# Sinkhorn's column sums: over the tiles on VectorE first, then over the tokens on TensorE

## The edit

A new step `tile_sums` on VectorE adds the gates over the eight tiles into `col`. The step `sums` is then a product of ones with `col`, of 48 columns for group 0 and 16 for group 1 in place of 384 and 128, and VectorE takes the reciprocal of the result straight from PSUM. The reduction from PSUM and the reciprocal over SBUF go. An iteration has five steps in the plan where it had four, spread over the same stretch of slots.

```diff
--- before.py
+++ after.py
@@ -142,7 +142,7 @@
         return d - self.duos_per_expert[g] if e else None
 
     def sinkhorn(self, g, first=0, stop=SINKHORN_ITERS):
-        return [(kind, g, it) for it in range(first, stop) for kind in ("sums", "col_scale", "row_sums", "row_scale")]
+        return [(kind, g, it) for it in range(first, stop) for kind in ("tile_sums", "sums", "col_scale", "row_sums", "row_scale")]
 
     def selection(self, g):
         return [("rank", g)] + [("top", g, r, k) for r in range(M // 8) for k in range(3)] + [("lists", g), ("choose", g)]
@@ -166,7 +166,8 @@
         "bound": 0.3}
 
 BANKLESS = {"store_stats", "store_rows", "front_stats", "front_rows", "x_stats", "xn", "x_sum", "resid", "head_stats",
-            "head_scale", "square", "bound_rows", "col_scale", "row_sums", "row_scale", "top", "pick", "put"}
+            "head_scale", "square", "bound_rows", "tile_sums", "col_scale", "row_sums", "row_scale",
+            "top", "pick", "put"}
 
 
 def bank_uses(slots):
@@ -710,6 +711,10 @@
     def group_gates(g):
 
         return gates[:, routing.groups[g][0]:routing.groups[g][1]]
+
+    def of(g, m):
+
+        return m[:, routing.groups[g][0]:routing.groups[g][1]]
 
     def gates_by_tile(g):
 
@@ -953,15 +958,9 @@
                     last = pe.transpose(ps[0:1, 0:P], bound[:, 0:1], ident[:, :])
                 elif kind == "sums":
                     g, it = at
-                    if it:
-                        pe.wait_ge(s["scaled"], routing.scaled(g, it))
-                    elif store_of:
-                        for t in range(T - 2, T):
-                            await_read(pe, store_of[routing.groups[g][1] - 1], "gate", t)
-                    else:
-                        pe.wait_ge(s["gates_in"], 16)
-                    last = product(ps[:, 0:T * E * routing.size(g)],
-                                   [(ones[:, :], group_gates(g).rearrange("p b t e -> p (b t e)"))])
+                    pe.wait_ge(s["scaled"], routing.scaled(g, it) + 1)
+                    last = product(ps[:, 0:E * routing.size(g)],
+                                   [(ones[:, :], of(g, col).rearrange("p b e -> p (b e)"))])
                 elif kind == "rank":
                     g, = at
                     many = 2 * E * routing.size(g)
@@ -1362,16 +1361,25 @@
                     j, h = at
                     ps = await_full(dve, seg, *st)
                     read(dve.tensor_reduce(norm_max[:, seg.front, j, h:h + 1], ps[:, :], AX.X, ALU.max), seg, *st)
+                elif kind == "tile_sums":
+                    g, it = at
+                    if it:
+                        dve.wait_ge(s["scaled"], routing.scaled(g, it))
+                    elif store_of:
+                        for t in range(T - 2, T):
+                            await_read(dve, store_of[routing.groups[g][1] - 1], "gate", t)
+                    else:
+                        dve.wait_ge(s["gates_in"], 16)
+                    dve.tensor_reduce(of(g, col), group_gates(g).rearrange("p b t e -> p b e t"), AX.X, ALU.add) \
+                       .then_inc(s["scaled"], 1)
                 elif kind == "sums":
                     g, it = at
                     ps = await_full(dve, seg, *st)
-                    read(dve.tensor_reduce(of(g, col), ps[:, 0:T * E * routing.size(g)].rearrange(
-                        "p (b t e) -> p b e t", t=T, e=E), AX.X, ALU.add), seg, *st)
+                    read(dve.reciprocal(of(g, col_r).rearrange("p b e -> p (b e)"), ps[:, 0:E * routing.size(g)]),
+                         seg, *st)
                 elif kind == "col_scale":
                     g, it = at
                     await_read(dve, seg, "sums", g, it)
-                    dve.reciprocal(of(g, col_r), of(g, col)).then_inc(s["scaled"], 1)
-                    dve.wait_ge(s["scaled"], routing.scaled(g, it) + 1)
                     dve.tensor_tensor(group_gates(g), group_gates(g), of(g, col_r).unsqueeze(2).to_broadcast(
                         [P, routing.size(g), T, E]), ALU.mult).then_inc(s["scaled"], 1)
                 elif kind == "row_sums":
@@ -1464,10 +1472,6 @@
                                       ALU.is_gt).then_inc(s["shift_known"], 1)
                     dve.wait_ge(s["shift_known"], 1)
 
-            def of(g, m):
-
-                return m[:, routing.groups[g][0]:routing.groups[g][1]]
-
             def invert(blk):
 
                 dve.wait_ge(s["acc_copied"], blk + 1)
```

## The computation

```python
x = x + L0_conv(_gn(x))                    # linear attention
t = _to_tokens(x)
t = t + L1_attn(_ln_t(t))                  # softmax attention, 8 heads
t = t + L1_ffn(_ln_t(t))                   # experts

# in L1_ffn:
gate_logits = einsum('bhnd,hde->bhne', xh, gate_weight)    # (8, 1, 1024, 8)
t = log(clip(gate_logits, 1e-6))
for _ in range(8):                         # SINKHORN_ITERS
    t = t - logsumexp(t, axis=-2)          # over the 1024 tokens: the column sums
    t = t - logsumexp(t, axis=-1)          # over the 8 experts: the row sums
gates = exp(t)
vals, idx = top_k(swapaxes(gates, -1, -2), 1024 // 8)      # 128 tokens for each expert
# each expert's product with its tokens, times the gate, put back at the tokens' places
```

## Where the time went without the edit

| what | before |
|---|---|
| time, median of 3 runs | 1685.39 us (1684.38 to 1686.43) |
| the profiled execution's own time, its span | 1685.74 us, 1683.7 us |
| TensorE (PE) busy | 1405.0 us, 83% of the span |
| VectorE (DVE) busy | 1059.8 us, 63% |
| ScalarE (ACT) busy | 870.7 us, 52% |
| GpSimd (POOL) busy | 591.7 us, 35% |
| mean granted TensorE clock | 0.909 of full speed |
| chain that ended last | PE 49%, DVE 19%, issue 10%, POOL 9%, ACT 7% |

### Profiler output for the unedited kernel

How to read it: one execution, slowest core, us unless ns; L and a number is a source line. 1 busy time by engine, 2 the same in 40 slices (tenths; PEclk the granted TensorE clock), 3 DMA queues, 4 the chain that set the end, 5 groups by cost and what they waited for, 6 DMA issues and landing times.

```text
span 1683.7 us, 27948 instructions
## 1 busy us (share of the span) xinstructions
PE 1405.0 (83%) x10311; PEld 928.2 (55%) x10311; DVE 1059.8 (63%) x2037; ACT 870.7 (52%) x1251; POOL 591.7 (35%) x1142
## 2 busy tenths in 40 slices
PE   5678889889989898989898989889987978976552
PEld 3445556556656555655556565656564555555342
DVE  3326676657665767585748575767569699745731
ACT  2346566656656564656555656565655555521010
POOL 1402530552044404340344124421452033455663
PEclk8799999999989998999899989998999998977786
DMA  2042005300440035003500260017000360243442
GB/s 69 26 106 57 1 26 129 103 9 26 102 125 14 26 82 145 13 27 76 151 14 2 69 181 13 2 50 185 30 2 1 83 193 14 82 150 101 141 131 72
DMA packets 66014, 119.07 MB, mean 71 GB/s; under 512 B 10321, under 2 KB 46162, under 8 KB 65874
## 3 DMA queue, kind: packets, MB, share of 16 engines
q1 hardware_dynamic: 56640, 92.04, 20.4%
q0 software_dynamic: 8192, 25.17, 4.9%
q10 hardware_dynamic: 1042, 0.01, 0.0%
HBM read 29.11 MB, written 33.55 MB: 37 GB/s over the span
## 4 chain that ended last, share of the span: by engine, by line
PE 49%; DVE 19%; issue 10%; POOL 9%; ACT 7%; SPq 2%; another core or an unknown queue 1%; DMA 1%; ACTq 0%; POOLq 0%; DVEq 0%
PE shared L873 29%; PE acc L851 8%; PE scores L829 7%; DVE prob_sum L1489 7%; ACT probs L1123 3%; PE shared L868 2%; DVE acc_sb L1474 2%; PE acc L861 2%; ACT rows L1030 1%; POOL out_dram L1228 1%; PE acc L848 1%; DVE best_i L1406 1%; DVE bn L1249 1%; DVE work L1408 1%
## 5 line engine op out<-in xcount | busy, mean ns | idle before, releaser
L1123 ACT ACTIVATE probs<-scores 128x1024 f32<-128x1024 f32 x512 | 515.8, 1024 | 290.9 <-PE scores L829 143.6
L1489 DVE TENSOR_TENSOR prob_sum<-prob_sum,probs 128x512 f32<-128x512 f32 x640 | 425.9, 724 | 0.0
L829 PE MATMUL scores<-query_stack,key_stack 96*128 96x256 f32 x2048 | 347.0, 309 | 47.3 <-ACT probs L1123 42.9
L829 PEld LDWEIGHTS scores<-query_stack,key_stack 96*128 96x128 f32 x2048 | 280.5, 196 | 127.5 <-ACT probs L1123 79.8
L851 PE MATMUL acc<-probs,v_all 128*32 128x256 f32 x4096 | 304.6, 406 | 0.0
L1156 POOL TENSOR_TENSOR attn_T<-acc_sb 128x256 f32<-128x256 f32 x64 | 60.8, 950 | 419.1 <-DVE acc_sb L1474 406.9
L873 PE MATMUL shared<-w_sb,chan 128*128 128x512 f32 (+1 forms) x512 | 192.3, 513 | 5.0 <-DVE chan L1310 5.0
L851 PEld LDWEIGHTS acc<-probs,v_all 128*32 128x32 f32 x4096 | 118.3, 114 | 118.8 <-issue 47.3
L873 PE MATMUL shared<-chan,w1T 128*128 128x512 f32 x256 | 127.5, 623 | 9.4 <-DVE lo L1359 6.5
L873 PEld LDWEIGHTS shared<-w_sb,chan 128*128 128x128 f32 x512 | 93.2, 196 | 64.5 <-issue 58.3
L1474 DVE RECIPROCAL acc_sb<-acc_sb 128x256 f32<-128x256 f32 x64 | 111.7, 1745 | 20.2 <-ACT acc_sb L1113 19.4
(11 more groups left out here) (168 smaller groups left out, 2032.8 us busy)
## 6 DMA issues: line engine op xcount, KB each, us to landing
query_stack<-hi SPq DMA_DIRECT2D x128, 128.0 KB, 2.4
key_stack<-hi SPq DMA_DIRECT2D x128, 128.0 KB, 2.5
x_sb<-in_x_dram SPq DMA_DIRECT2D x8, 1024.0 KB, 5.9
key_stack<-lo SPq DMA_DIRECT2D x64, 128.0 KB, 2.5
query_stack<-lo SPq DMA_DIRECT2D x64, 128.0 KB, 2.5
out_dram<-resid SPq DMA_DIRECT2D x16, 512.0 KB
tokens_scratch<-resid SPq DMA_DIRECT2D x16, 512.0 KB
tokens_scratch<-rows SPq DMA_DIRECT2D x16, 512.0 KB, 3.0
```

Source lines behind the costliest of these rows:

```text
L829: last = pe.matmul(score_ps[u % 2][:, QB * r:QB * (r + 1)], key_stack[stack, HG * g + r, P * kt:P * (kt + 1)], query_stack[stack, HG * g + ...
L1123: act.activation(probs[:, u % PROBS, :], score_ps[u % 2][:, :], ACT.Exp, scale=DH ** -0.5) \
L1489: dve.tensor_tensor(total[:, part], probs[:, (u - 1) % PROBS, part] if kt == 1 else total[:, part], probs[:, u % PROBS, part], ALU.add).th ...
```

## Expected

In group 0 TensorE and VectorE could each hold up the other; the tail was a ping-pong between them. Terms: -4 (short product) + 4 (waits) + 2 (tail) = about +2 us, so 1687 us, range 1681 to 1692.

## Measured

Run time went up by 1.5%.

The change makes the kernel slower: 1711.95 us, the median of 8 runs (1708.74 to 1715.85), beside 1685.77 us of the kernel before, 10 runs beside them; ratio 1.0153 [1.0138, 1.0168], about 26 us. Measured again later beside one of the experiments it was 1712.22 against 1688.84 us, ratio 1.0132 [1.0105, 1.016].

What follows compares the result with a forecast made beforehand.

Steps and rivals of the forecast that it cites:

- About 0.5 us more for each of the eight, which gives back the 4 us: Group 0, inside attention: TensorE awaits the new reduction behind other VectorE work, about 0.5 us in each of eight iterations.
- the way to the slower side: Group 0: TensorE waits behind VectorE's probability sums, 1.3 us a pair of adds, in most iterations; 1693 us; slower, chance 0.32.
- The single wait of 0.9 us before the change: Group 0 of the kernel before: only one product waited, 0.9 us, for the scaled gates.
- The 4 us saved on the short product: Group 0: 48 columns instead of 384 take about 0.5 us from TensorE eight times, 4 us at most.
- VectorE's work hardly changes, 0.55 us: Group 0: a 0.55 us reduction over SBUF replaces the one from PSUM, so VectorE's work hardly changes.
- The tail, some +2 to +3 us: Group 1: reduction, handover and product stand on the chain, +0.7 us for about four turns, nearly +3 us, some saved.

## Afterwards

### Why the prediction was wrong

The prediction was 1687 us, no change (1681 to 1692); measured were 1711.95 us against 1685.77, ratio 1.0153 [1.0138, 1.0168], and 1712.22 against 1688.84 us when measured again, ratio 1.0132 [1.0105, 1.016].

**The main cause.** TensorE works through a fixed order, and the change puts a VectorE reduction just ahead of a product in it. During attention that reduction queues behind VectorE's other work (a reciprocal of 1.74 us, probability sums of 1.3 us a pair), and TensorE stands idle with all of the attention's products behind it. With all of the change's operations, but the reduction issued at the end of the iteration before, the kernel took 1.0019 [1.0005, 1.0032] of the time before; with the reduction moved back to just ahead of the product and nothing else changed, 1.0086 [1.0059, 1.0112]. In the stretch of the six batches' Sinkhorn iterations, from the first scaling by the column sums to the last, TensorE's waits for the column sums were 2.9 us in the one and 15.5 in the other, and the stretch took 75.8 and 85.3 us (79.8 before the change, 87.7 after it). So this place is shown to cost about 11 us, of the 23 to 26 us that the change cost; the rest is not shown to be the same thing.

**"About 0.5 us more for each of the eight, which gives back the 4 us": this step failed.** It priced TensorE's wait for the new reduction in the eight iterations of the six batches. The waits were 12.7 us in six of the eight iterations, not 4 in all, and the stretch took 7.9 us longer instead of the same. The prediction saw that the product would have to await VectorE's other work, and named it as the way to the slower side, but priced it at 1693 us. The single wait of 0.9 us before the change, which it set beside this, says little of VectorE's queue: in the iteration looked at, the gates had been ready 2.7 us before the product started.

**TensorE's clock: a term that the sum did not have.** TensorE's idle time in that stretch rose from 10.8 to 17.8 us, and all its matmuls but the short product together took about 5 us longer, at a granted clock of 0.88 instead of 0.91. Between the late and the early place of the reduction it was 5.2 us more idle and 4.2 us more busy, at 0.90 and 0.95. So the longer waits came together with slower matmuls; no run separates the two. The clock does not follow the idle time alone: two profiles with the old code had 10.8 us of idle time each, at 0.91 and 0.98.

**The 4 us saved on the short product: right as TensorE's busy time.** It fell from 7.3 to 3.1 us in seven of the eight iterations, from 1.04 to 0.44 us a pair. That the stretch gets shorter by it is not shown. With the reduction early it took 75.8 us against 79.8, but the kernel before with only an empty step added took 76.5.

**"VectorE's work hardly changes, 0.55 us": nearly right in all, mis-sized for the reduction.** VectorE's busy time rose by 2.1 us. The reduction over the tiles took 0.83 us, where the row sums over as many elements took 0.54 and the old reduction from PSUM, with the same order of reading, 0.56. Cut down to one tile (0.19 us), the changed kernel came to 1.0068 [1.0043, 1.0093] of the time before, and the stretch from 87.7 to 81.2 us. The Trainium skill, page SBUF — State Buffer, in the section Door 1: The DMA port swizzle, says that SBUF is read in lines of 16 bytes and that each access that goes on to a new line pays. The tile reduction steps 32 bytes from element to element and the row sums 4, and the trace agrees with the rule, 0.83 against 0.54 us.

**The tail, some +2 to +3 us: right in its way, a little low.** The iterations of the two batches took 31.5 us for 28.4, and 32.6 measured again. The chain shows the reduction (0.30 us of it), the handover (0.14) and the product standing in the open behind the experts' read, as forecast. With the change in this group alone the kernel took 1.006 [1.0043, 1.0076] of the time before, about 10 us more, of which its own stretch had 3.9.

**What the sum left out: the stretch between.** 9.4 of the 21.8 us between the two profiled spans lie where nothing was changed, between the two groups. Most of it is one place: a leg of the attention, from one of VectorE's reciprocals to the next, that took 18.8 and 20.3 us in the two profiles of the full change and 12.0 to 12.5 in all eight others. In it VectorE waits 7.0 and 8.6 us, while TensorE's loads of weights come with gaps of about a microsecond and GpSimd issues gathers for the experts. The gathers alone do not explain it: the kernel before issues its own in the same leg, the first 6.1 us after its start, where the changed kernel's came after 7.2 us. A filler product in each wait of the changed kernel took the whole from 1712.22 to 1704.05 us, and that leg from 20.3 back to 12.0 us. The granted clock of the stretch was 0.83 with the filler and without. The Trainium skill, page TensorE: Matmul & The Clock Gate, section What's actually happening, says that the array's clock follows how busy TensorE has lately been. The filler run agrees in direction (mean granted clock 0.906 against 0.902), but it gained nothing where the filler stands, so the clock is not shown to be the cause. Nor is a late start by itself: with the change for the six batches alone their stretch took 87.0 us, and the stretch between 178.2, as before. What holds VectorE and TensorE up in that leg remains open.

### What to carry to other kernels

When work is moved to another engine, ask in which place of that engine's queue it will stand and who is stopped behind it, not only how long it takes. A product that needs results ready for long costs its own time; one that needs an instruction just issued on a busy engine costs that engine's backlog as well, so issue the producer as soon as its inputs exist (here at the end of the iteration before: 15.5 us of waits became 2.9). And leave room in the range for a kernel whose late stretches react to timing: here 9 of 22 us were lost in code that had not changed, most of them in one place, and filler products elsewhere took that place's loss away.

### What the hardware showed that was not expected

- Adding work made the kernel faster: 16 pairs of filler matmuls, 1712.22 to 1704.05 us.
- A reduction of the same 384 elements in each partition cost VectorE 0.83 us from SBUF with a step of 32 bytes between the elements, 0.54 us without a step, and 0.56 us with the step from PSUM.
- A float32 matmul over 48 columns is not eight times shorter than one over 384: 278 against 486 ns in the median.
- Execution to execution, the unchanged stretch of group 0 takes 76.5 to 79.8 us in the three profiles with the old code there; the one of 79.8 us ran at a granted clock of 0.91, the one of 76.5 at 0.98. The stretch in the kernel before, as its length, then busy us of PE, PEld, DVE, ACT and POOL (instructions), granted clock, DMA share and GB/s:

```profile
1260.90:1340.70 79.80, 68.99 (x462) 41.27 (x465) 63.57 (x122) 40.82 (x58) 12.21 (x35) 0.91 0.18 41
```

And in the one with the empty step:

```profile
1261.30:1337.80 76.50, 65.73 (x471) 40.07 (x471) 63.59 (x121) 42.12 (x59) 12.46 (x35) 0.98 0.19 42
```
